# Attention heads on eight cores: projections dealt out by columns, maxima 17 instead of 18 slots ahead, rope's VectorE work in two steps, weights requested first

**Profile.** How to read it: one execution, slowest core, us unless ns; L and a number is a source line. 1 busy time by engine, 2 the same in 40 slices (tenths; PEclk the granted TensorE clock), 3 DMA queues, 4 the chain that set the end, 5 groups by cost and what they waited for, 6 DMA issues and landing times.

```text
span 1130.7 us, 15637 instructions; the slowest of 8 cores (1120.9 to 1130.7 us)
## 1 busy us (share of the span) xinstructions
PE 1032.1 (91%) x5304; PEld 786.4 (70%) x5304; DVE 750.8 (66%) x1826; ACT 568.6 (50%) x1175; POOL 309.5 (27%) x189
## 2 busy tenths in 40 slices
PE   2967999999999999999999987889997999998858
PEld 2755777777767777777777754558885888876647
DVE  7735757867867777777777689862574325827752
ACT  4503657767666766666677585761212010217610
POOL 2113332543533524425325102050041000014310
PEclk9989899999999999999999998899998999997969
DMA  7042134243253252343432351627202003125101
GB/s 243 1 103 73 29 88 98 72 106 80 67 124 76 67 128 58 95 105 80 105 75 75 67 128 52 198 69 266 75 1 74 1 4 127 74 54 110 57 1 37
DMA packets 39469, 94.47 MB, mean 84 GB/s; under 512 B 13502, under 2 KB 14558, under 8 KB 39390
## 3 DMA queue, kind: packets, MB, share of 16 engines
q1 hardware_dynamic: 39102, 92.43, 30.3%
q0 software_dynamic: 288, 1.05, 0.2%
HBM read 47.09 MB, written 10.44 MB: 51 GB/s over the span
## 4 chain that ended last, share of the span: by engine, by line
PE 68%; DVE 12%; SPq 6%; ACT 5%; DMA 4%; issue 4%; POOL 1%; ACTq 0%; DVEq 0%; POOLq 0%
PE banks L802 16%; PE banks L1823 14%; PE banks L702 8%; PE banks L587 5%; PE banks L653 4%; SPq L639 3%; PE banks L455 2%; DMA kst<-srck_lo 2%; PE banks L829 2%; PE banks L2057 2%; PE banks L2162 2%; PE banks L1813 2%; ACT prob_hi L674 2%; DVE prob_lo L681 1%; PE banks L2131 1%
## 5 line engine op out<-in xcount | busy, mean ns | idle before, releaser
L665 ACT ACTIVATE banks<-banks 128x512 f32<-128x512 f32 (+3 forms) x384 | 184.7, 481 | 145.4 <-PE banks L656 77.0
L681 DVE TENSOR_TENSOR prob_lo<-banks,prob_hi 128x512 fp32r<-128x512 f32 (+3 forms) x384 | 211.1, 550 | 16.2 <-ACT prob_hi L674 15.6
L674 ACT CAST prob_hi<-banks 128x512 fp32r<-128x512 f32 (+3 forms) x384 | 185.1, 482 | 8.3
L614 DVE CUSTOM_DVE_ANT_0 banks<-banks,mask_max 128x384 f32<-128x384 f32 (+3 forms) x256 | 126.1, 493 | 77.4 <-PE banks L587 76.5
L587 PE MATMUL banks<-kst,qst 96*128 96x512 f32 (+3 forms) x384 | 154.3, 402 | 14.0 <-DMA kst<-srck_lo 9.2
L653 PE MATMUL banks<-qst,kst 98*128 98x512 f32 (+3 forms) x384 | 139.8, 364 | 10.6 <-DVE prob_lo L681 8.4
L802 PE MATMUL banks<-xt_hi,wq_hi 128*128 128x512 f32 x336 | 135.9, 405 | 9.0 <-POOL wq_lo L1029 7.7
L702 PE MATMUL banks<-prob_hi,vst 128*66 128x512 f32 (+3 forms) x384 | 134.4, 350 | 5.2 <-ACT y_out L717 4.4
L617 DVE TENSOR_REDUCE m_part<-banks 128x1 f32<-128x512 f32 x128 | 88.2, 689 | 73.8 <-PE banks L587 73.7
L802 PE MATMUL banks<-xt_lo,wq_hi 128*128 128x512 f32 x336 | 134.6, 401 | 0.0
L802 PE MATMUL banks<-xt_hi,wq_lo 128*128 128x512 f32 x336 | 134.6, 400 | 0.0
(11 more groups left out here) (279 smaller groups left out, 1956.9 us busy)
## 6 DMA issues: line engine op xcount, KB each, us to landing
wq_raw<-w_qkv_dram SPq DMA_DIRECT2D x24, 512.0 KB, 3.9
X<-x_in_dram SPq DMA_DIRECT2D x8, 1024.0 KB, 9.3
qst<-srcq_hi SPq DMA_DIRECT2D x64, 128.0 KB, 2.4
kst<-srck_hi SPq DMA_DIRECT2D x64, 128.0 KB, 2.4
w_raw<-w_base_dram SPq DMA_DIRECT2D x12, 512.0 KB, 5.9
qst<-srcq_lo SPq DMA_DIRECT2D x32, 128.0 KB, 2.4
kst<-srck_lo SPq DMA_DIRECT2D x32, 128.0 KB, 2.4
y<-y_out SPq DMA_DIRECT2D x64, 64.0 KB, 2.0
```

Of the source, the lines that this page charges most:

```text
L614: dve.tensor_tensor_reduce(out=scores, in0=scores, in1=mask_max[:, HALF - (k1 - k0):HALF], scale=1.0, scalar=LOWEST, op0=ALU.add, op1=ALU. ...
L665: act.activation(scores, scores, ACT.Exp, scale=SCALE_A).then_inc(SA.exp_done, 1)
L674: act.copy(phl[0][:, u % HA.ring, 0:q1 - q0], main_bank(u)[:, 0:q1 - q0]).then_inc(SA.hi_done, 1)
L681: dve.tensor_tensor(phl[1][:, u % HA.ring, 0:q1 - q0], main_bank(u)[:, 0:q1 - q0], raw(phl[0][:, u % HA.ring, 0:q1 - q0]), ALU.subtract).t ...
```

**Old kernel.**

- time, median of 3 runs: 1132.61 us (1132.56 to 1134.54)
- the profiled execution: 1132.52 us, span of the slowest core 1130.7 us
- TensorE (PE) busy: 1032.1 us, 91% of the span
- VectorE (DVE), ScalarE (ACT), GpSimd (POOL) busy: 66%, 50%, 27%
- granted clock of TensorE, mean of the cores: 0.962 to 0.968
- stacking copy, 128 KB, issue to landing: 2.4 us

**Computes.**

```python
qkv = jnp.einsum('btc,oc->bto', x, w_attn)            # x: layer norm of the input, T = 1024, C = 1024
q, k, v = jnp.split(qkv, 3, axis=-1)                  # 32 heads of 32
...
q = _apply_rope(q, cos, sin)
k = _apply_rope(k, cos, sin)
scores = jnp.einsum('bhqd,bhkd->bhqk', q, k) / jnp.sqrt(jnp.asarray(hd, x.dtype))
scores = jnp.where(causal, scores, jnp.asarray(-jnp.inf, x.dtype))
attn = jax.nn.softmax(scores, axis=-1)
y = jnp.einsum('bhqk,bhkd->bhqd', attn, v)
...
ascores = jnp.einsum('bhqd,xhkd->bhqk', q, ak) / jnp.sqrt(jnp.asarray(C, x.dtype))
ascores = gating[0] * jax.nn.softmax(ascores.astype(jnp.float32), axis=-1).astype(q.dtype)
y = y + jnp.einsum('bhqk,xhkd->bhqd', ascores, av)
```

**Modification.** The projections' 24 matmuls per half are dealt to slots so that each goes where the fewest columns are so far (`shares`), and the values' projections get seven slots each instead of five. The maxima run 17 slots ahead instead of 18, and their order is turned by one, so that each slot keeps the tile of maxima it had. The row of maxima is copied one slot later. Rope's two VectorE operations stand in different slots, and several small steps move by a slot or more. In the prologue the second group's query weights are requested ahead of the stacking copies, and the early query projection takes two matmuls in each of the last 12 slots.

```diff
@@ -80,12 +80,12 @@
     def __init__(self):
         order = ((0, 1), (7, 1), (1, 1), (6, 1), (2, 1), (5, 1), (3, 1), (4, 1), (0, 0), (3, 0), (1, 0), (2, 0))
         self.main = [(t, max(t * P, h * HALF), (h + 1) * HALF) for t, h in order]
-        order = ((2, 0), (4, 1), (5, 1), (6, 0), (7, 0), (7, 1), (6, 1), (3, 0), (1, 0), (4, 0), (0, 0), (5, 0))
+        order = ((4, 1), (5, 1), (6, 0), (7, 0), (7, 1), (6, 1), (3, 0), (1, 0), (4, 0), (0, 0), (5, 0), (2, 0))
         self.max = [(t, h * HALF, min((h + 1) * HALF, (t + 1) * P), t if h == 0 else 4 + t) for t, h in order]
         self.n = len(self.main)
         self.items = self.n + 1
         self.slots = 4 * self.n
-        self.lead = self.n + 6
+        self.lead = self.n + 5
         self.banks = 3
         self.ring = 4
         self.lag = 2
@@ -748,18 +748,34 @@
                                c == CC - 1 and (a, x) == PRODUCTS[-1])
 
 
-        PROJECT_AT = {Q0: range(41, 48), Q1: range(0, 7), K0: range(7, 14), K1: range(14, 21), V0: range(25, 30), V1: range(30, 35)}
-        KEYS_VALUES_AT, TURN_KEYS_AT = range(21, 25), 26
-        SCORES_AT, TURN_V_AT = (36, 37), (38, 39)
-        COPY_OUT_AT = {0: Q0, 7: Q1, 14: K0, 21: K1, 30: V0, 35: V1}
-        ADAPTER_EVICT, ADAPTER_OUT_AT = 25, (37, 38)
-        ROPE_DVE_AT, ROPE_HI_AT = (1, 8, 15, 22), (4, 11, 18, 25)
-        ADAPTER_KEYS_DVE, VALUES_AT = 27, (39, 40)
-        RECIPROCALS = 6
+        PROJECT_AT = {Q0: range(41, 48), Q1: range(0, 7), K0: range(7, 14), K1: range(14, 21), V0: range(24, 31), V1: range(31, 38)}
+        KEYS_VALUES_AT, TURN_KEYS_AT = range(21, 24), 25
+        SCORES_AT, TURN_V_AT = (33, 39), (38, 41)
+        COPY_OUT_AT = {0: Q0, 7: Q1, 14: K0, 21: K1, 31: V0, 38: V1}
+        ADAPTER_EVICT, ADAPTER_OUT_AT = 24, (34, 40)
+        ROPE_DVE_AT, ROPE_HI_AT = ((1, 3), (9, 11), (15, 16), (22, 23)), (5, 13, 18, 25)
+        ADAPTER_KEYS_DVE, VALUES_AT = 28, (39, 43)
+        RECIPROCALS = 7
         ADAPTER_EARLY = (37, 38)
         WEIGHTS, STACKS = (16, 30, 36), (27, 29, 39, 1)
         DENOMINATORS, STORE, ADAPTER_STORE = 4, 14, 41
         PROJECTION = 3 * CC
+
+        def step_columns(k):
+
+            (_, s0, s1), (_, m0, m1, _), (_, v0, v1) = (HA.main[(k + 1) % HA.n], HA.max[(k + HA.lead) % HA.n],
+                                                        HA.main[(k - HA.lag) % HA.n])
+            return s1 - s0 + m1 - m0 + 2 * (v1 - v0)
+
+        def shares(slots):
+
+            count = dict.fromkeys(slots, 0)
+            for _ in range(PROJECTION):
+                k = min(slots, key=lambda k: step_columns(k) + HALF * count[k])
+                count[k] += 1
+            return count
+
+        PROJECT_SHARE = {job: shares(slots) for job, slots in PROJECT_AT.items()}
 
         def rope_count(g, i):
 
@@ -794,10 +810,9 @@
                     yield (job_bank(g, job), wq[part][a][:, c, :], xt[x][:, c, half * HALF:(half + 1) * HALF],
                            c == 0 and (a, x) == (0, 0), c == CC - 1 and (a, x) == PRODUCTS[-1])
 
-        def pe_job_step(pe, products, slots, k):
-
-            at, n = slots.index(k), len(slots)
-            for _ in range(PROJECTION * at // n, PROJECTION * (at + 1) // n):
+        def pe_job_step(pe, products, count):
+
+            for _ in range(count):
                 o, a, x, start, stop = next(products)
                 mm = pe.matmul(o, a, x, start=start, stop=stop)
                 if stop:
@@ -823,8 +838,8 @@
                     pe.wait_ge(SA.raw_in, rope_count(g, 2))
                 else:
                     pe.wait_ge(a_vt_in, 2)
-            n = 2 * CC // steps
-            for part, c in [divmod(i, CC) for i in range(step * n, (step + 1) * n)]:
+            n = 2 * CC
+            for part, c in [divmod(i, CC) for i in range(step * n // steps, (step + 1) * n // steps)]:
                 for m, (x, a) in enumerate(PRODUCTS):
                     mm = pe.matmul(out[0:AK, part * P:(part + 1) * P], at[x][:, c, :], wq[1 + part][a][:, c, :],
                                    start=c == 0 and m == 0, stop=c == CC - 1 and m == 2)
@@ -938,14 +953,16 @@
             act.wait_ge(SA.stk_in[3], 96 * g)
             act.copy(src[p][0][:, cols], turn[:, cols]).then_inc(SA.src_hi, 1)
 
-        def dve_a_rope(dve, g, i):
+        def dve_a_rope(dve, g, i, step):
 
             n, cols = rope_count(g, i), slice(i % 2 * HALF, (i % 2 + 1) * HALF)
-            dve.wait_ge(SA.raw_in, n)
-            dve.wait_ge(rope_done, n - 1)
-            dve.stream_shuffle(rot[:], turn[:, cols], [(i + HD // 2) % HD for i in range(HD)]).then_inc(turned, 1)
-            dve.wait_ge(turned, n)
-            dve.tensor_tensor(rot[:], rot[:], sin[:, cols], ALU.mult).then_inc(sin_done, 1)
+            if step == 0:
+                dve.wait_ge(SA.raw_in, n)
+                dve.wait_ge(rope_done, n - 1)
+                dve.stream_shuffle(rot[:], turn[:, cols], [(i + HD // 2) % HD for i in range(HD)]).then_inc(turned, 1)
+            else:
+                dve.wait_ge(turned, n)
+                dve.tensor_tensor(rot[:], rot[:], sin[:, cols], ALU.mult).then_inc(sin_done, 1)
 
 
 
@@ -1095,7 +1112,7 @@
                 pe_max(pe, g, k + HA.lead, last=not more)
                 for job, products in jobs.items():
                     if k in PROJECT_AT[job]:
-                        pe_job_step(pe, products, PROJECT_AT[job], k)
+                        pe_job_step(pe, products, PROJECT_SHARE[job][k])
                 if more:
                     if k in KEYS_VALUES_AT:
                         pe_a_adapter_keys_values(pe, g + 1, KEYS_VALUES_AT.index(k), len(KEYS_VALUES_AT))
@@ -1143,8 +1160,9 @@
                 if k == RECIPROCALS and not first:
                     dve_a_result_reciprocals(dve, g - 1)
                 if more:
-                    if k in ROPE_DVE_AT:
-                        dve_a_rope(dve, g + 1, ROPE_DVE_AT.index(k))
+                    for i, at in enumerate(ROPE_DVE_AT):
+                        if k in at:
+                            dve_a_rope(dve, g + 1, i, at.index(k))
                     if k == ADAPTER_KEYS_DVE:
                         dve_a_adapter_keys_values(dve, g + 1)
                     if k in VALUES_AT:
@@ -1191,8 +1209,8 @@
                     sp_a_result_store(sp, g - 1)
                 if k in STACKS[:3] and more:
                     sp_stack(sp, g + 1, STACKS.index(k))
-                if (k + 5) % HA.n == 0 and ((k + 5) // HA.n < 4 or more):
-                    sp_max_rows(sp, g, (k + 5) // HA.n, last=not more)
+                if (k + 4) % HA.n == 0 and ((k + 4) // HA.n < 4 or more):
+                    sp_max_rows(sp, g, (k + 4) // HA.n, last=not more)
                 if k in ADAPTER_EARLY and more == 1:
                     sp_adapter_scores(sp, ADAPTER_EARLY.index(k))
                 if k == ADAPTER_STORE and more:
@@ -1209,10 +1227,10 @@
 
         def sp_a(sp):
 
+            sp_a_weights(sp, 1, 0)
             for part in range(2):
                 for h in range(3):
                     sp_stack(sp, 0, h, first=True, parts=(part,))
-            sp_a_weights(sp, 1, 0)
             sp_max_rows(sp, 0, 0)
             sp_a_adapter_values(sp, 0)
             sp_a_adapter_store(sp, 0)
@@ -1227,7 +1245,7 @@
             groups(pool, pool_a_group)
 
         FIRST_KEYS = HA.n + 3
-        FIRST_QUERIES_AT = range(4, HA.lead)
+        FIRST_QUERIES_AT = range(HA.lead - PROJECTION // 2, HA.lead)
 
         def pe_a(pe):
 
@@ -1244,7 +1262,7 @@
             for v in range(HA.lead):
                 pe_max(pe, 0, v, first=True)
                 if v in FIRST_QUERIES_AT:
-                    pe_job_step(pe, early, FIRST_QUERIES_AT, v)
+                    pe_job_step(pe, early, 2)
                 if v == FIRST_KEYS - 1:
                     pe_a_adapter_keys_values(pe, 0, 0, 1)
                     pe_a_turn_adapter_keys(pe, 0)
```

**Effect.** The kernel now needs 0.68% more time.

The changed kernel takes 1141.55 us (median of 20 runs) against 1134.25 us for the kernel before (20 runs beside them), a ratio of 1.0068 with a 95% interval of 1.0049 to 1.0086. It is slower by about 7.7 us by that ratio, 7.3 us between the medians; 1120 us, 13 us faster, had been forecast.

A forecast was written before the change was run, and what follows sets the result against it. The prediction took TensorE as the bound in the eight groups of heads (busy 69.15 of 70 us). Its terms, -1 - 8 - 7 - 1 + 4 = -13 us, took 1132.6 to about 1120 us, range 1111 to 1131.

The forecast's parts named there:

- the waits for rows of maxima lengthen by "an estimated 4 us in all": Heads' scores on TensorE: rows have three slots, 5.1 us, instead of four, so waits for them grow, costing 4 us.
- The rival named in the prediction: Most of 32 heads wait about 1 us for their row; over 30 us lost, near 1147 us; slower: chance 0.09.
- The first maxima of each group no longer wait for the stacked keys, -8 us: Each new group's first maxima matmul comes one slot, 1.70 us, later while the keys' copy keeps its slot: about 8 us go.
- The weights requested first, -7 us: Prologue, early query projection: next weights requested before 18 stacking copies arrive in time; 7 of 7.7 us waiting go.
- the wait behind the first rope, -1 us: Before the groups: TensorE's 3.4 us wait shrinks by about 1 us, since ScalarE takes that half one slot later.
- Dealing by columns removes no work, -1 us: In the 384 slots: moving columns and stretching the values' projections from 10 to 14 slots only fills gaps, 1 us.

**Why the prediction was wrong.**

**The main cause.** The changed kernel is 0.7% slower because of one copy in the last group of heads. Each head's row of maxima is copied by two small DMAs into the stacked queries, and the head's first scores on TensorE wait for it. In the last group the third head's copy moved from slot 19 to slot 20, and in slot 20 the same queue first issues seven loads of 512 KB. The copy then took 9.9 us to land instead of 2.8, and TensorE stood idle for it 9.3 to 12.6 us on every core. With these loads issued one slot later and nothing else touched, the changed kernel took 1131.9 us instead of 1141.6, a ratio of 0.9973 to the kernel before; with the loads one slot earlier in the kernel before, that kernel took 1.006 of its time. On both sides the difference lies in the last group alone: 92.3 us became 82.1, and 81.1 became 89.2.

**The step that failed: the waits for rows of maxima lengthen by "an estimated 4 us in all".** They lengthened by 19 us (1.6 to 20.6 us over all slots, mean of the cores). The prediction counted slots from the transpose of the maxima to the scores (three, 5.1 us) and priced the loss from a lead that is 1.70 us shorter, by waits that in the kernel before were 0.7 us at most. That prices a row whose copy goes out when it is ready. It did not ask what else the queue issues in the slot into which the copy moves. In the last group that was 3.67 MB of loads and one wait of 10.7 us in the mean of the cores; without this term the change would have been a gain of some 2 us, as the run with the loads behind the row shows (0.9973).

**The same step, in the other groups.** Between 130 and 655 us the waits for rows rose from 1.6 us to 8.8 us in the mean of the cores, 7 us more, against the 4 us estimated for the whole kernel. This is not a general shortage of time either: in each group it is one head's row, which waits 2.8 us in the queue behind the trip of the previous group's softmax denominators through DRAM (3.2 us from its first issue to the row's). The kernel before had the same 2.8 us in its queue, row ready at 280.09 us and issued at 282.87, and TensorE waited 0.3 us for it, because the scores came one slot later. With the seven loads behind the row, and this row issued ahead of the trip, the waits in this stretch fell from 9.0 to 1.1 us and the kernel from 1131.9 to 1120.4 us. That is more than the waits: matmuls also ran slower after some of them, since the granted clock had fallen to 0.50 for some 3 us, which is an estimated 4 us of the gain. The prediction had priced a wait at its length alone.

**The rival named in the prediction.** It had said that the time could come out slower if most of the 32 heads waited about 1 us for their rows, with about 1147 us. The object was right, the rows of maxima, and the shape wrong: one head of each group waited 1 to 2.4 us, one head of the last group 12.6 us on the slowest core, the others nearly nothing.

**The first maxima of each group no longer wait for the stacked keys, -8 us.** Right in direction, half in size. These waits fell from 7.5 to 3.8 us in the mean of the cores; on the slowest core 7 waits up to 2.2 us became 4 up to 1.3 us. The prediction took the copy to stay where it was while the matmul comes 1.70 us later; why the waits shrank by less was not followed further.

**The weights requested first, -7 us, and the wait behind the first rope, -1 us.** The early query projection's wait for its weights, 7.7 us on the slowest core, is gone in the changed kernel, and a new one of 1.6 us for the stacked keys stands in the same stretch. The slots start 6.6 us earlier (medians 102.2 and 95.5 us), and with this edit alone in the kernel before 5.5 us earlier. The waits of the scores for low parts in this stretch, the wait behind the first rope among them, went from 3.0 to 2.4 us in the mean of the cores, and to 2.6 us with the weights alone; the cores differ by more than that (1.0 to 3.6 us in the changed kernel).

**Dealing by columns removes no work, -1 us.** Not isolated by a run. TensorE's busy time hardly changed (1032.1 and 1034.6 us). With the seven loads behind the row and the second head's row ahead of the denominators, the slots take 636.2 us against 645.5 us for the kernel before with the weights first, 9 us less. In the first seven groups TensorE's waits are 7 us shorter: about 4 for the stacked keys, 2 for ScalarE's eviction of results (`y_out`), 1.4 for low parts of probabilities. Whether the dealing, the shorter lead or the moved rope gives the last two remains open.

**The sum as it should have been**, from the traces: -6.6 (prologue) -3.8 (stacked keys) +7.2 (head 1's row in each group) +11.9 (rows in the last group) is +8.7 us; measured were 7.3 us between the medians. The sum leaves out TensorE's other waits in the slots, which became 3.5 us shorter in all, and its busy time there, which became 1.7 us longer.

**What to carry to other kernels.**

When a change moves a small copy by one slot, list what the same queue issues in the old and in the new slot, in the prologue and in the last iteration too, before pricing the slack in slots. A copy that a matmul waits for is issued ahead of bulk loads and ahead of anything that blocks the queue on a round trip, even where today's slack hides it. Slack that hides a queue delay shows as no wait at all; it is read from the time between "ready" and "issued" in the timeline, not from the list of waits. And a removed wait can give back more than its length, so look at the granted clock behind it.

**What the runs showed of the hardware.**

A copy of 4 KB issued behind seven loads of 512 KB on one queue took 9.90 us to land, against 2.84 us for the same kind of copy with nothing large ahead of it, and issuing those seven took the queue itself 4.58 us.

Reordering one queue took 9.4 us of waits from TensorE's matmuls in the first seven groups and shortened these groups by 14.7 us. The same 3020 matmuls were busy 5.3 us less; slice lengths times what the granted clock lacked to 1.00 came to 0.9 us instead of 5.0. In one place TensorE had stood idle 1.96 us, and its clock was at 0.50 for some 3.4 us from then on; after another idle time of 2.06 us it was not, and no run here shows what decides between the two.
